# Loading a 0/1 adjacency as bfloat16 through GpSimd's casting transfers instead of as int32 through SyncE's queue

## The chip, the cores and the metric

One core of a Trainium2 chip runs one launch. The metric is the device time of that launch in microseconds (us), the median of several runs; every trace is one profiled execution on the same core. The engines are TensorE (PE, its weight loads PEld), VectorE (DVE), ScalarE (ACT), GpSimd (POOL) and SyncE (SP, which only issues transfers).

## The reference

Two graph attention layers over 8192 nodes with 64 features; both use the same 8192 x 8192 int32 matrix `adj` of zeros and ones.

```python
for W, a, slope in ((W0, a0, 0.2), (W1, a1, 0.01)):
    h  = maximum(layernorm(x), 0)
    Wh = h @ W                                        # 8192 x 64
    e  = leaky_relu((Wh @ a[:64]) + (Wh @ a[64:]).T, slope)
    e  = where(adj > 0, e, -huge)
    x  = x + elu(softmax(e, axis=1) @ Wh)
```

## The kernel before, in words

Rows of the result are worked on in 64 tiles of 128 nodes. A leaky ReLU is linear on either side of zero, so a tile's softmax product splits into two sums: over the neighbours where the score is positive ("steep") and where it is not ("shallow"). Each is a product of a 0/1 matrix with fixed values (`steep_values`, `shallow_values`), 64 matmuls of 128 columns of the adjacency at a time (`product`, L538).

The 0/1 matrices come in three steps. **Chunks**: a tile's 8192 columns are 8 chunks of 1024. For a chunk, ACT makes `sign` (score above the threshold or not, L353, bfloat16), and in layer 0 DVE makes `mask` from the loaded adjacency (`adj_in > 0`, L743, float8). **Packing**: PE packs 16 rows of either into the bits of a 16-bit word, with 8 matmuls of each kind per chunk (`pack_chunk`, L525), put between the products, one chunk after every 16 products. **Unpacking**: DVE reads the words (L787, L791), ands and xors them (L802, L805), and unpacks them with 8 shifts of 512 words for either matrix (`unpack`, L821) into `work`. The packed adjacency of all tiles stays in `packed_adj`, so layer 1 needs neither `adj_in` nor `mask`; it packs signs alone.

**Order.** Everything is written by hand with semaphores; each engine runs its own list in order. In the loop over tiles k, DVE makes masks of tile k + 1 (chunks 4 to 7) and of tile k + 2 (chunks 0 to 3), the unpackings of k and k + 1, and the epilogue of tile k - 1 (L851 to L861: add the partial sums, divide, add the mean for empty rows). POOL then finishes tile k - 1 (`rows`, L280 to L292: the two halves of the elu and the residual), ACT makes the exponential between (L412), and POOL stores the rows (L295) and loads the next tile's residual `x_in` (L275).

**The adjacency's transfers.** SP issues them (`load_adj`, L217 to L223; tile 0 at L250): 512 transfers of 128 rows of 4 KB, into 8 slots of `adj_in`. A slot is loaded again as soon as its mask has been made (the wait on `mask_ready`, L220). They wait behind the transfers of x, the weights and the thresholds in SP's list.

**Between the layers** `adj_in` and `mask` are used again as float32 scratch for layer 1's normalisation (`scratch`, L119, `small`, L126). SP waits there for the masks of all but the last four chunks (L240) and, part by part, for the stored rows of layer 0 (L246).

Of the kernel before, what the change touches and what calls it, by code (L numbers as in the profile page):

```python
# [55 lines left out]
def two_layer_graph_attention(nc, x, adj, W0, a0, W1, a1, identity_in, powers_in, out):  # L56
# [19 lines left out]
    with ExitStack() as ctx:  # L76
# [17 lines left out]
        adj_in = sb("adj_in", [P, ADJ_SLOTS, CHUNK], I32)  # L94
        mask = sb("mask", [P, MASK_SLOTS, CHUNK], FP8)
# [23 lines left out]
        for space in (packed[:].bitcast(F32), adj_in[:].rearrange("p a b -> p (a b)").bitcast(F32)):  # L119
# [6 lines left out]
        for space in (packed[:, 0:TILES * TW // 2].bitcast(F32), mask[:].rearrange("p a b -> p (a b)").bitcast(F32)):  # L126
# [86 lines left out]
        def _(sp):  # L213
# [3 lines left out]
            def load_adj(k):  # L217
                for c in range(CHUNKS):

                    sp.wait_ge(mask_ready, CHUNKS * k + (c - ADJ_SLOTS + 1))  # L220
                    sp.dma_start(adj_in[:, c % ADJ_SLOTS, :],
                                 adj[bass.ds(k * P, P), c * CHUNK:(c + 1) * CHUNK]
                                 ).then_inc(adj_loaded[c % ADJ_SLOTS], 16)  # L223

            for l, (W, a, _) in enumerate(LAYERS):
# [22 lines left out]
                if l == 0:  # L248
                    for c in range(CHUNKS):
                        sp.dma_start(adj_in[:, c, :], adj[0:P, c * CHUNK:(c + 1) * CHUNK]).then_inc(adj_loaded[c], 16)  # L250
# [9 lines left out]
                if l == 0:  # L260
                    with sp.Fori(1, TILES) as k:
                        load_adj(k)
# [3 lines left out]
        def _(pool):  # L266
            for l in range(2):
                src = x if l == 0 else x1
                dst = x1 if l == 0 else out

                def rows(k, first=False):
                    if not first:
                        pool.wait_ge(out_ready, l * TILES + k)
                    pool.nop(nofuse=True)
                    pool.dma_start(x_in[:], src[bass.ds(k * P, P), :]).then_inc(x_in_loaded, 16)  # L275

                    n = l * TILES + k
                    pool.wait_ge(epi, EPI_STEPS * (n + 1))
                    pool.nop(nofuse=True)
                    nc.gpsimd.tensor_scalar(e_mid[:, 1, :], e_mid[:, 0, :], 0.0, None, ALU.min).then_inc(neg_ready, 1)  # L280
                    nc.gpsimd.tensor_scalar(e_mid[:, 3, :], e_mid[:, 0, :], 0.0, -1.0, ALU.max, ALU.add  # L281
                                            ).then_inc(elu_step, 1)
                    pool.wait_ge(elu_step, 2 * n + 1)
                    pool.wait_ge(x_in_loaded, 16 * (n + 1))
                    pool.nop(nofuse=True)
                    nc.gpsimd.tensor_tensor(e_mid[:, 3, :], e_mid[:, 3, :], x_in[:], ALU.add).then_inc(elu_step, 1)  # L286
                    pool.wait_ge(elu_step, 2 * n + 2)
                    pool.wait_ge(exp_ready, n + 1)
                    if not (l == 0 and isinstance(k, int) and k == 0):
                        pool.wait_ge(out_stored, 16 * n)  # L290
                    pool.nop(nofuse=True)
# [653 lines left out]
```

## Time and profile before

| | |
|---|---|
| Time, median of 3 runs (lowest to highest) | 1521.12 us (1521.05 to 1522.78) |
| Span of the profiled execution | 1520.1 us |
| Busy: PE, DVE, ACT, POOL | 1340.8, 1301.2, 1271.4, 413.1 us |
| Transfers in all | 290.16 MB |
| Layer 0's loop over tiles, about | 85 to 850 us |
| Layer 1's loop over tiles, about | 930 to 1515 us |

The span runs from the first to the last instruction; the time of a run is about 1 us longer here. Times below are us from the span's start, unless marked ns. "Busy" is an engine's own time with an instruction. Matmuls are pipelined and their ends are modelled, so a matmul's or a weight load's start is more certain than its length; a distance between two starts is what to go by. The name behind an arrow in brackets is what ended an engine's idle time.

### The profile page before, as it was taken

How to read it: one execution, taken by the hardware profiler on the slowest of the kernel's cores; microseconds unless marked ns; L12 is line 12 of the kernel's file. 1: busy time of each engine (PE TensorE's matmuls, PEld its weight loads, DVE VectorE, ACT ScalarE, POOL GpSimd, SP SyncE). 2: the span in 40 equal slices, each digit the busy share in tenths (PEclk: the TensorE clock that was granted, in tenths of full speed). 3: DMA queues.
4: the chain of work that ended last, by engine and by line, in shares of the span. 5: the costliest groups of instructions: out<-in, count | busy, mean ns of one | idle time of the engine just before them, and what ended most of it. 6: DMA issues, size and time to landing. Idle time of an engine off the chain costs nothing.

```text
span 1520.1 us, 79027 instructions
## 1 busy us (share of the span) xinstructions
PE 1340.8 (88%) x28890; PEld 1311.3 (86%) x28890; DVE 1301.2 (86%) x4199; ACT 1271.4 (84%) x1765; POOL 413.1 (27%) x772
## 2 busy tenths in 40 slices
PE   3289999999999999999999646999999999999997
PEld 3179888888888888888888536999999999999997
DVE  7889999999999999999999986777777777777775
ACT  3578888788888888888888349999999999999994
POOL 0002333222233332222333200223332233323233
PEclk9589999999999999999999867999999999999999
DMA  6499999999999999999999220000000000000000
GB/s 170 167 335 356 354 349 353 346 351 356 351 352 349 350 351 346 356 351 353 351 349 347 66 112 4 7 7 7 7 8 8 7 7 7 8 8 7 7 7 10
DMA packets 100417, 290.16 MB, mean 191 GB/s; under 512 B 29984, under 2 KB 30240, under 8 KB 99872
## 3 DMA queue, kind: packets, MB, share of 16 engines
q1 hardware_dynamic: 92192, 281.32, 52.3%
q0 software_dynamic: 8192, 8.40, 1.6%
q8 instruction: 20, 0.33, 0.1%
q14 instruction: 13, 0.11, 0.0%
HBM read 285.41 MB, written 4.26 MB: 191 GB/s over the span
## 4 chain that ended last, share of the span: by engine, by line
PE 86%; issue 5%; DVE 4%; ACT 0%; POOL 0%; DVEq 0%; POOLq 0%; ACTq 0%
PE acc_steep L538 33%; PE acc_shallow L538 32%; PE pack L525 20%; PE feat L494 1%; DVE mask L597 0%; ACT sign L353 0%; DVE mask L607 0%; DVE adj_in L751 0%; DVE adj_in L715 0%; DVE adj_in L713 0%; DVE work L821 0%; DVE adj_in L617 0%; DVE adj_in L599 0%; PE turn L481 0%; DVE total L851 0%
## 5 line engine op out<-in xcount | busy, mean ns | idle before, releaser
L353 ACT ACTIVATE sign<-thresholds,s_row 128x1024 bf16<-128x1024 f32 x1024 | 1084.6, 1143 | 3.0 <-PE pack L525 3.0
L538 PE MATMUL acc_steep<-steep_values,work 128*128 128x130 f16 x8192 | 564.8, 220 | 13.4 <-DVE work L821 7.3
L538 PE MATMUL acc_shallow<-shallow_values,work 128*128 128x130 f16 x8192 | 559.0, 220 | 1.0 <-issue 1.0
L538 PEld LDWEIGHTS acc_steep<-steep_values,work 128*128 128x128 fp8e4 x8192 | 484.1, 97 | 17.4 <-issue 17.3
L538 PEld LDWEIGHTS acc_shallow<-shallow_values,work 128*128 128x128 fp8e4 x8192 | 480.7, 97 | 0.0
L525 PE MATMUL pack<-powers,sign 128*128 128x8 bf16 x8192 | 440.6, 166 | 13.2 <-ACT sign L353 8.9
L525 PEld LDWEIGHTS pack<-powers,sign 128*128 128x128 bf16 x8192 | 386.6, 96 | 13.9 <-issue 13.9
L743 DVE TENSOR_SCALAR mask<-adj_in 128x1024 fp8e4<-128x1024 int32 x512 | 339.8, 712 | 15.0 <-DVE e_mid L861 11.8
L525 PE MATMUL pack<-powers,mask 128*128 128x8 bf16 x4096 | 265.3, 166 | 68.3 <-issue 53.6
L280 POOL TENSOR_SCALAR e_mid<-e_mid 128x64 f32<-128x64 f32 x128 | 78.7, 615 | 904.8 <-DVE e_mid L861 904.8
L525 PEld LDWEIGHTS pack<-powers,mask 128*128 128x128 fp8e4 x4096 | 243.1, 96 | 88.6 <-issue 88.5
L821 DVE TENSOR_SCALAR work<-steep_words 128x512 uint16<-128x512 uint16 x1024 | 229.3, 293 | 0.0
L821 DVE TENSOR_SCALAR work<-shallow_words 128x512 uint16<-128x512 uint16 x1024 | 217.3, 284 | 0.2
L791 DVE TENSOR_SCALAR sign_words<-pack 128x256 uint16<-128x256 f32 x192 | 80.0, 417 | 28.7 <-PE pack L525 28.6
L392 ACT ACTIVATE sums<-acc_shallow,scale_c 128x65 f32<-128x65 f32 x64 | 20.2, 316 | 98.5 <-PE acc_shallow L538 98.5
L281 POOL TENSOR_SCALAR e_mid<-e_mid 128x64 f32<-128x64 f32 x128 | 99.0, 774 | 0.0
L832 DVE TENSOR_SCALAR sums<-acc_shallow,scale_c 128x65 f32<-128x65 f32 x64 | 18.4, 287 | 85.7 <-PE acc_shallow L538 85.7
L802 DVE TENSOR_TENSOR steep_words<-packed_adj,sign_words 128x512 uint16<-128x512 uint16 x128 | 54.6, 426 | 28.9 <-DVE sign_words L791 28.1
L851 DVE TENSOR_REDUCE total<-sums 128x65 f32<-128x260 f32 x128 | 76.9, 601 | 0.1
L292 POOL TENSOR_TENSOR x_out<-e_mid 128x64 f32<-128x64 f32 x128 | 58.8, 460 | 29.5 <-POOL e_mid L286 27.8
L286 POOL TENSOR_TENSOR e_mid<-e_mid,x_in 128x64 f32<-128x64 f32 x128 | 51.5, 402 | 30.8 <-POOL e_mid L281 28.8
L805 DVE TENSOR_TENSOR shallow_words<-packed_adj,steep_words 128x512 uint16<-128x512 uint16 x128 | 55.5, 433 | 4.4
(166 smaller groups left out, 782.1 us busy)
## 6 DMA issues: line engine op xcount, KB each, us to landing
adj_in<-in_adj SPq DMA_DIRECT2D x512, 512.0 KB, 5.0
thresholds<-threshold SPq DMA_DIRECT2D x4, 2048.0 KB, 9.4
x_in<-in_x POOLq DMA_DIRECT2D x64, 32.0 KB, 5.4
x_after_layer<-x_out POOLq DMA_DIRECT2D x64, 32.0 KB, 6.1
x_in<-x_after_layer POOLq DMA_DIRECT2D x64, 32.0 KB, 1.9
out_x<-x_out POOLq DMA_DIRECT2D x64, 32.0 KB, 1.8
packed_adj<-in_x SPq DMA_DIRECT2D x2, 512.0 KB, 5.4
adj_in<-x_after_layer SPq DMA_DIRECT2D x2, 512.0 KB, 5.8
```

What stands on the lines that cost most here:

```text
L280: nc.gpsimd.tensor_scalar(e_mid[:, 1, :], e_mid[:, 0, :], 0.0, None, ALU.min).then_inc(neg_ready, 1)
L281: nc.gpsimd.tensor_scalar(e_mid[:, 3, :], e_mid[:, 0, :], 0.0, -1.0, ALU.max, ALU.add).then_inc(elu_step, 1)
L292: nc.gpsimd.tensor_tensor(x_out[:], e_mid[:, 3, :], e_mid[:, 2, :], ALU.add).then_inc(out_ready, 1)
L353: nc.scalar.activation(sign[:, c % SIGN_SLOTS, :], thresholds[:, c * CHUNK:(c + 1) * CHUNK], ACT.Sign, bias=s_row[:, bass.ds(k, 1)]).then_ ...
L525: mm = pe.matmul(pack[half][:, kind, at * WORDS:(at + 1) * WORDS], tiles[:, c % slots, b * P:(b + 1) * P], powers[:], start=True, stop=True)
L538: mm = pe.matmul(acc[w][:, 0:values.shape[2] * C1], work[:, w, b, :], values[:, b, :, :].rearrange("p t c -> p (t c)"), start=(b == 0), st ...
L743: nc.vector.tensor_scalar(mask[:, c % MASK_SLOTS, :], adj_in[:, c % ADJ_SLOTS, :], 0.0, None, ALU.is_gt, saturate=False).then_inc(mask_rea ...
L791: nc.vector.tensor_scalar(sign_words[:, half * HW:(half + 1) * HW], pack[half][:, 1, :], float(2 ** BITS - 1), 0.5, ALU.add, ALU.mult).the ...
L802: nc.vector.tensor_tensor(steep_words[:], here, sign_words[:], ALU.bitwise_and).then_inc(split_step, 1)
L805: nc.vector.tensor_tensor(shallow_words[:], here, steep_words[:], ALU.bitwise_xor).then_inc(split_step, 1)
L821: ins = nc.vector.tensor_scalar(to[:, :, b * WORDS:(b + 1) * WORDS], words, shift, TWO_TWICE, op, ALU.bitwise_and)
L851: ins = nc.vector.tensor_reduce(total[:], sums[:, 0:parts, :].rearrange("p t c -> p c t"), AX.X, ALU.add)
```

## The change

The transfers of `adj` move from SP's queue to POOL's, and cast on the way: they read int32 from memory and write bfloat16. `adj_in` and `mask` are now both bfloat16, slices of one tile `landing`, so the mask instruction (same line of code) goes from 16-bit to 16-bit elements, and PE's weights for packing the mask are bfloat16 instead of float8. In return SP takes over the residual's loads and the stores of rows from POOL. POOL's list is written out new: the loads for tile k + 2 (chunks 4 to 6), then `rows` of tile k - 1, then the load of chunk 7 and of tile k + 3's first four chunks. In layer 0 the last two tiles' `rows` on SP stand between layer 1's third and fourth load of x, and SP now waits for all masks before the first of these.

```diff
-        adj_in = sb("adj_in", [P, ADJ_SLOTS, CHUNK], I32)
-        mask = sb("mask", [P, MASK_SLOTS, CHUNK], FP8)
+        landing = sb("landing", [P, 36 * 512], BF16)[:]
+        adj_in = landing[:, 0:ADJ_SLOTS * CHUNK].rearrange("p (a c) -> p a c", c=CHUNK)
+        mask = landing[:, ADJ_SLOTS * CHUNK:(ADJ_SLOTS + MASK_SLOTS) * CHUNK].rearrange("p (a c) -> p a c", c=CHUNK)
...
         @block.sync
-            def load_adj(k):
-                for c in range(CHUNKS):
-
-                    sp.wait_ge(mask_ready, CHUNKS * k + (c - ADJ_SLOTS + 1))
-                    sp.dma_start(adj_in[:, c % ADJ_SLOTS, :],
-                                 adj[bass.ds(k * P, P), c * CHUNK:(c + 1) * CHUNK]
-                                 ).then_inc(adj_loaded[c % ADJ_SLOTS], 16)
+            def rows(l, k):
+                src, dst = (x, x1) if l == 0 else (x1, out)
+                n = l * TILES + k
+                if not (l == 0 and isinstance(k, int) and k == 0):
+                    sp.wait_ge(out_ready, n)
+                sp.dma_start(x_in[:], src[bass.ds(k * P, P), :]).then_inc(x_in_loaded, 16)
+                sp.wait_ge(out_ready, n + 1)
+                sp.dma_start(dst[bass.ds(k * P, P), :], x_out[:]).then_inc(out_stored, 16)
...
-                    sp.wait_ge(mask_ready, CHUNKS * TILES - HALF_CHUNKS)
+                    sp.wait_ge(mask_ready, CHUNKS * TILES)
...
+                    if l == 1 and h == LAST:
+                        rows(0, TILES - 2)
+                        rows(0, TILES - 1)
...
         @block.gpsimd
+            def load_adj(k, *chunks):
+                for c in chunks:
+                    if not (isinstance(k, int) and k == 0):
+                        pool.wait_ge(mask_ready, CHUNKS * k + (c - ADJ_SLOTS + 1))
+                    pool.dma_start(adj_in[:, c % ADJ_SLOTS, :],
+                                   adj[bass.ds(k * P, P), c * CHUNK:(c + 1) * CHUNK]
+                                   ).then_inc(adj_loaded[c % ADJ_SLOTS], 16)
...
+            H = HALF_CHUNKS
+            load_adj(0, *range(CHUNKS))
+            load_adj(1, *range(CHUNKS))
...
+            def step_of(k, next2=True, next3=True):
+                if next2:
+                    load_adj(k + 2, H, H + 1, H + 2)
+                rows(0, k - 1)
+                if next2:
+                    load_adj(k + 2, H + 3)
+                if next3:
+                    load_adj(k + 3, *range(H))
...
+            with pool.Fori(2, TILES - 3) as k:
+                step_of(k)
```

POOL's loop over tiles of layer 0, before (the names are those of the tiles; ISA and REGISTER_ALU are waits and address arithmetic):

```order
L275 ISA
L275 DMA x_in<-in_x 128x64
L278 ISA
L280 TENSOR_SCALAR e_mid<-e_mid 128x64
L281 TENSOR_SCALAR e_mid<-e_mid 128x64
L283 ISA
L284 REGISTER_ALU
L286 TENSOR_TENSOR e_mid<-e_mid,x_in 128x64
L287 REGISTER_ALU
L290 REGISTER_ALU
L292 TENSOR_TENSOR x_out<-e_mid 128x64
L295 DMA x_after_layer<-x_out 128x64
```

The same loop of POOL in the changed kernel, from the third load ahead of `rows` to the first behind it:

```order
L278 DMA landing<-in_adj 128x1024
L284 REGISTER_ALU
L286 TENSOR_SCALAR e_mid<-e_mid 128x64
L287 TENSOR_SCALAR e_mid<-e_mid 128x64
L289 ISA
L290 REGISTER_ALU
L292 TENSOR_TENSOR e_mid<-e_mid,x_in 128x64
L293 REGISTER_ALU
L296 REGISTER_ALU
L298 TENSOR_TENSOR x_out<-e_mid 128x64
L278 ISA
```

Eight adjacency loads now stand in one round of the loop, three ahead of `rows` and five behind it; the load of `x_in` and the store of `x_out` are gone from it.

SP behind the thresholds of layer 0, before, the start of its loop over tiles:

```order
L259 DMA thresholds<-threshold 128x4096 x2
L261 UNCONDITIONAL_BRANCH
L261 ISA
L221 ISA
L221 DMA adj_in<-in_adj 128x1024
L220 REGISTER_ALU
```

SP at the same place in the changed kernel:

```order
L261 DMA thresholds<-threshold 128x4096 x2
L223 DMA x_in<-in_x 128x64
L225 DMA x_after_layer<-x_out 128x64
L264 UNCONDITIONAL_BRANCH
L223 ISA
L223 DMA x_in<-in_x 128x64
L224 REGISTER_ALU
L225 DMA x_after_layer<-x_out 128x64
```

Where SP issued eight adjacency loads for a tile it now issues one load and one store of rows.

## Rows read from the trace of the kernel before

**Rows 1.** Windows: stretch, length, then busy time and count by engine, clock, DMA.

```profile
core 0: us, PE busy (x) PEld busy (x) DVE busy (x) ACT busy (x) POOL busy (x), PEclk, DMA share, GB/s
5.00:10.00 5.00, 0.00 (x0) 0.00 (x0) 3.56 (x4) 0.91 (x1) 0.00 (x0) 1.00 1.34 218
...
84.00:95.00 11.00, 10.69 (x226) 10.25 (x225) 7.69 (x19) 6.86 (x8) 0.00 (x0) 0.74 1.02 403
108.00:840.00 732.00, 672.87 (x15469) 651.40 (x15467) 693.88 (x2053) 603.80 (x906) 223.48 (x361) 1.00 0.98 349
```

**Rows 2.** Timeline of DVE over one tile of layer 0: start, length, instruction, [idle before].

```profile
409.49 0.41 DVE L787 CAST packed_adj<-pack 128x256 f32 x1
...
411.26 1.76 DVE L821 TENSOR_SCALAR work<-steep_words 128x512 uint16<-128x512 uint16 x8
412.94 1.88 DVE L743 TENSOR_SCALAR mask<-adj_in 128x1024 fp8e4<-128x1024 int32 x3
...
418.95 2.76 DVE L743 TENSOR_SCALAR mask<-adj_in 128x1024 fp8e4<-128x1024 int32 x4 [0.19 <-DVE e_mid L861]
421.63 0.41 DVE L787 CAST packed_adj<-pack 128x256 f32 x1
```

**Rows 3.** Instructions grouped by line and shape: count, busy time, mean ns, idle before.

```profile
L743 DVE TENSOR_SCALAR mask<-adj_in 128x1024 fp8e4<-128x1024 int32 x512 | 339.8, 712 | 15.0 <-DVE e_mid L861 11.8 <-PE pack L525 1.8 <-issue 1.1
...
L525 PEld LDWEIGHTS pack<-powers,sign 128*128 128x128 bf16 x8192 | 386.6, 96 | 13.9 <-issue 13.9
...
L525 PEld LDWEIGHTS pack<-powers,mask 128*128 128x128 fp8e4 x4096 | 243.1, 96 | 88.6 <-issue 88.5
...
L762 DVE TENSOR_SCALAR shallow_values<-packed_adj 128x4096 f16<-128x4096 f32 x1 | 2.3, 2299 | 0.0
```

**Rows 4.** Timeline of PE's weight loads for products, layer 0.

```profile
403.54 0.94 PEld L538 LDWEIGHTS acc_steep<-steep_values,work 128*128 128x128 fp8e4 x16
...
406.21 0.94 PEld L538 LDWEIGHTS acc_steep<-steep_values,work 128*128 128x128 fp8e4 x16
```

**Rows 5.** Timeline of POOL: first, middle and last steady tile of layer 0; layer 1.

```profile
103.10 0.87 POOL L280 TENSOR_SCALAR e_mid<-e_mid 128x64 f32<-128x64 f32 x1 [100.91 <-DVE e_mid L861]
...
399.24 0.55 POOL L275 DMA_DIRECT2D x_in<-in_x  x1 [0.36 <-issue]
406.79 0.87 POOL L280 TENSOR_SCALAR e_mid<-e_mid 128x64 f32<-128x64 f32 x1 [7.01 <-DVE e_mid L861]
407.15 1.15 POOL L281 TENSOR_SCALAR e_mid<-e_mid 128x64 f32<-128x64 f32 x1
...
409.24 0.50 POOL L292 TENSOR_TENSOR x_out<-e_mid 128x64 f32<-128x64 f32 x1 [0.22 <-POOL e_mid L286]
...
843.75 0.89 POOL L280 TENSOR_SCALAR e_mid<-e_mid 128x64 f32<-128x64 f32 x1 [7.00 <-DVE e_mid L861]
...
1199.13 0.43 POOL L281 TENSOR_SCALAR e_mid<-e_mid 128x64 f32<-128x64 f32 x1
...
1207.86 0.38 POOL L280 TENSOR_SCALAR e_mid<-e_mid 128x64 f32<-128x64 f32 x1 [4.84 <-DVE e_mid L861]
...
1211.57 0.55 POOL L275 DMA_DIRECT2D x_in<-x_after_layer  x1 [0.42 <-issue]
1216.94 0.38 POOL L280 TENSOR_SCALAR e_mid<-e_mid 128x64 f32<-128x64 f32 x1 [4.83 <-DVE e_mid L861]
```

**Rows 6.** Transfers by kind: count, KB each, median us from issue to landing.

```profile
adj_in<-in_adj SPq DMA_DIRECT2D x512, 512.0 KB, 5.0
...
x_in<-in_x POOLq DMA_DIRECT2D x64, 32.0 KB, 5.4
...
x_in<-x_after_layer POOLq DMA_DIRECT2D x64, 32.0 KB, 1.9
```

**Rows 7.** Timeline at the start: SP's first adjacency loads, DVE's first wait.

```profile
6.37 1.22 DVE L597 TENSOR_REDUCE packed_adj<-packed_adj 128x16 f32<-128x1024 f32 x1 [4.99 <-DMA packed_adj<-in_x]
...
12.92 4.91 SPq L250 DMA_DIRECT2D adj_in<-in_adj  x8
```

More of the change, by code:

```diff
@@ L118, in two_layer_graph_attention @@
         scratch = []
-        for space in (packed[:].bitcast(F32), adj_in[:].rearrange("p a b -> p (a b)").bitcast(F32)):
+        for space in (packed[:].bitcast(F32), landing[:, 0:32 * 512].bitcast(F32)):
             end = space.shape[1]
@@ L125, in two_layer_graph_attention @@
         small = []
-        for space in (packed[:, 0:TILES * TW // 2].bitcast(F32), mask[:].rearrange("p a b -> p (a b)").bitcast(F32)):
+        for space in (packed[:, 0:TILES * TW // 2].bitcast(F32), landing[:, 32 * 512:].bitcast(F32)):
             space = space[:, space.shape[1] - 10 * BLOCKS - 2 * P:]
@@ L260, in _ @@
                 if l == 0:
-                    with sp.Fori(1, TILES) as k:
-                        load_adj(k)
+                    rows(0, 0)
+                    with sp.Fori(1, TILES - 2) as k:
+                        rows(0, k)
+                else:
+                    with sp.Fori(0, TILES) as k:
+                        rows(1, k)
+            sp.wait_ge(out_stored, 16 * 2 * TILES)
         @block.gpsimd
         def _(pool):
[L267 to L291, printed above, removed]
-                    nc.gpsimd.tensor_tensor(x_out[:], e_mid[:, 3, :], e_mid[:, 2, :], ALU.add).then_inc(out_ready, 1)
-                    pool.wait_ge(out_ready, n + 1)
-                    pool.nop(nofuse=True)
-                    pool.dma_start(dst[bass.ds(k * P, P), :], x_out[:]).then_inc(out_stored, 16)
-                if l == 1:
-                    pool.wait_ge(out_stored, 16 * TILES)
-                rows(0, first=(l == 0))
-                with pool.Fori(1, TILES) as k:
-                    rows(k)
@@ new lines, in rows @@
+            def rows(l, k):
+                n = l * TILES + k
+                pool.wait_ge(epi, EPI_STEPS * (n + 1))
+                pool.nop(nofuse=True)
+                nc.gpsimd.tensor_scalar(e_mid[:, 1, :], e_mid[:, 0, :], 0.0, None, ALU.min).then_inc(neg_ready, 1)
+                nc.gpsimd.tensor_scalar(e_mid[:, 3, :], e_mid[:, 0, :], 0.0, -1.0, ALU.max, ALU.add
+                                        ).then_inc(elu_step, 1)
+                pool.wait_ge(elu_step, 2 * n + 1)
+                pool.wait_ge(x_in_loaded, 16 * (n + 1))
+                pool.nop(nofuse=True)
+                nc.gpsimd.tensor_tensor(e_mid[:, 3, :], e_mid[:, 3, :], x_in[:], ALU.add).then_inc(elu_step, 1)
+                pool.wait_ge(elu_step, 2 * n + 2)
+                pool.wait_ge(exp_ready, n + 1)
+                if not (l == 0 and isinstance(k, int) and k == 0):
+                    pool.wait_ge(out_stored, 16 * n)
+                pool.nop(nofuse=True)
+                nc.gpsimd.tensor_tensor(x_out[:], e_mid[:, 3, :], e_mid[:, 2, :], ALU.add).then_inc(out_ready, 1)
@@ L305, in _ @@
+            step_of(1)
+            with pool.Fori(2, TILES - 3) as k:
+                step_of(k)
+            step_of(TILES - 3, next3=False)
+            step_of(TILES - 2, next2=False, next3=False)
+            step_of(TILES - 1, next2=False, next3=False)
+            rows(0, TILES - 1)
+            with pool.Fori(0, TILES) as k:
+                rows(1, k)
         @block.scalar
```

8 lines of the change are left out of this document (4 added, 4 removed).

## The prediction

> **What bounds the kernel now.** I read the windows first, because the shares of the whole span mix two layers. In layer 0's loop four resources are nearly full at once: of 732 us PE is busy 673, DVE 694, ACT 604, and the transfers take 98% at 349 GB/s [rows 1]. Shares alone can't say which of them sets the pace, so I go to one tile.
>
> POOL starts a tile's elu once per tile: the first at 103.10, the 62nd at 843.75 [rows 5]. That is 61 periods in 740.65 us, **12.14 us a tile**. DVE's list shows the same period, 409.49 to 421.63, and hardly a gap: the only wait at a mask in this tile is 0.19 us for DVE's own epilogue [rows 2]. Over all 512 masks the idle time ahead is 15.0 us, 11.8 of it that same wait, none of it a transfer [rows 3]. So DVE sets the period, though its share is only 95%: the rest is its own waits between dependent steps. The transfers look full, but nobody waits for them in the loop; an adjacency load lands 5.0 us after its issue [rows 6], with most of a tile in hand.
>
> PE is next. Between 403.54 and 406.21 it does two rounds of 16 products and 16 packing matmuls without a gap, 1.335 us a round [rows 4]. A tile has 8 rounds: PE needs **10.68 us**. Layer 1, which packs 64 matmuls fewer in a tile, has a period of 9.08, from 1207.86 to 1216.94 [rows 5]; the difference of 1.60 us is 25 ns for each of them. So 10.68 is what PE takes when nothing holds it up, and in layer 0 it loses 1.46 us a tile to DVE. ACT takes 604/732 of 12.14, 10.0 us [rows 1].
>
> **The change, part by part.**
>
> *Masks.* An instruction takes 712 ns for 1024 elements, 32-bit in and 8-bit out; one with 4096 elements, 32-bit in, 16-bit out, takes 2299 [rows 3]. The slope is 1587/3072, 0.517 ns an element, with some 183 ns fixed. Eight unpacking shifts of 512 16-bit elements take 1.76 us [rows 2], about 0.21 each when they follow one another; at 0.517 ns their elements alone would take 0.265. So 16-bit in and out runs faster, about twice: half the slope gives 0.132, which with a start-up of 0.08 fits the 0.21. A mask with 16 bits on both sides then saves 1024 x 0.258, **0.264 us**, and a tile's eight save 2.11. The lower bound is zero, if the comparison doesn't get that rate; nothing says so. DVE would need 12.14 - 2.11, 10.0 us. Against that, POOL's issues may hold DVE up, by nothing or by one shift each (0.21, 1.7 for eight); POOL issues `x_in` inside the eight shifts (at 399.24, where one period before 411.26 is 399.12), and those take the 1.76, so I stay near zero with 0.06 each, 0.5 in all. DVE ends between 10.0 and 10.5, **below PE's 10.68**.
>
> *PE's weights for packing.* The mask becomes bfloat16. Sign is bfloat16 and loads in 96 ns, mask in float8 in 96 [rows 3]: no cost. More SBUF is no cost either.
>
> *The transfers.* A tile still reads 128 x 8192 x 4 bytes, 4.19 MB, with 0.07 for rows in and out: 4.26 MB. No casting transfer is in the trace. If reading sets its rate, the nearest rows are the 403 GB/s that the plain loads reach while the loop fills (84 to 95) and the 349 that the loop asks for [rows 1]: 10.57 to 12.2 us a tile. I take the upper rate, since that row shows the queue pushed, the other only what DVE lets through. That leaves PE's 10.68 just above it.
>
> *POOL's list.* It loses two issues a tile and gets eight. An issue of 128 rows takes 0.55 us, with 0.36 idle ahead of it [rows 5]: 0.91, if the descriptors go by rows and not by bytes, which I take since the next rows to it are of the same 128 rows. Eight take 7.3. `rows` takes 2.95, from 406.79 to the end of the last addition at 409.74 [rows 5]. POOL needs some 10.2 us; with 0.36 more around `rows`, 10.6. That is **as much as PE**. POOL also waits in order: a load that waits for its mask holds back `rows` behind it, and with that the exponential on ACT. The loads stand in the order of DVE's masks, and the last one ahead of `rows` waits for the mask ahead of the epilogue, so the order itself doesn't block. A load that is 2 us late has some 3 us to spare, since 10.9 less 5.0 for landing is 5.9.
>
> With PE, transfers and POOL between 10.57 and 10.7 and no slack between them, I put the period at **10.9**, between 10.68 (PE undisturbed) and 11.3 (POOL at its rows' full gaps plus a wait of 0.7). 61 x (12.14 - 10.9) is **75.6 us**.
>
> *The start.* Eight loads of tile 0 now leave POOL from about 1.5 us; before, they left SP at 12.92, behind x [rows 7]. DVE's first instruction waits 4.99 us for x, which comes in small rows at 218 GB/s [rows 1, 7], and all of layer 0's preparation hangs on it. At worst x waits for all eight: 4.19 MB at 403 GB/s, 10.4 us; at best nothing. Both share the queues' engines, so I take the middle, **+5**.
>
> *Between the layers.* SP waits for four more masks, then issues three loads, then the rows of tiles 62 and 63. Their `x_in` leaves a few us later than it did. One tile's work on DVE stands between the last mask and the first use of x, so I take **+1**, with 0 and +5 as bounds: 5 is the landing of a load under load [rows 6].
>
> *Layer 1 and the end.* PE sets layer 1's 9.08; POOL and SP stand beside it. Moving its row transfers to SP costs nothing as long as PE covers it.
>
> Sum: 1520.1 - 75.6 + 5 + 1 = 1450.5 for the span. The median stands 1.0 above the span, so **1451.5**.
>
> **The rivals.**
>
> *POOL becomes the bound (slower).* POOL's own operations in layer 0 run beside DVE's masks, and L281 takes 1.15 us there against 0.43 in layer 1 [rows 5]: 0.72 more, so the two do get in each other's way. If every issue paid that, it would cost 1.63, eight 13.0, with `rows` and its gap 16.4 a tile: 61 x 4.2 is 256 more, with the start **1783**. At half the price 13.5 a tile, 1610. It decides from (12.14 - 3.3)/8 = 1.1 us an issue. Against it: the issue at 399.24 lies inside DVE's eight shifts and takes 0.55, like the one at 1211.57 in layer 1 [rows 5]. For it: that `x_in` lands after 5.4 us in layer 0, 1.9 in layer 1 [rows 6], though plain loads there take 5.0 as well, so the crowd explains it. The Trainium skill, "SBUF — State Buffer", section "SBUF: two separate sides", states this mechanism as a rule: while VectorE runs in a mode that takes both ports, GpSimd can't write descriptors, and it advises SyncE's queue instead. By its section "A bandwidth-pool intuition that's wrong" a transfer of 620 ns becomes 3100, which as an estimate would make eight 24.8 us and the kernel about 2500. The row at 399.24 doesn't agree. Chance 0.11.
>
> *The cast is slow (slower).* If casting halves the rate, or brings it to the 218 GB/s of the small rows [rows 1], a tile takes 19.5 us: 61 x 7.4 is 451, **1978**. It decides from 4.26 MB / 12.14, 351 GB/s. Nothing in the trace speaks for or against; eight slots are loaded ahead, but that covers no lasting shortage. Chance 0.09.
>
> *The transfers bind earlier.* 98% busy at 349 GB/s may mean that the loop stands near the limit, and a second queue's descriptors take a bit more: at 365 GB/s 11.67 a tile, 28.7 gained, **1498**. Chance 0.14, of which 0.04 end within 0.2% of before.
>
> *The mask doesn't get faster.* DVE stays at 12.14 and the start costs 6: **1527**. The unpacking's rate speaks against it. Chance 0.04.
>
> **How the numbers follow.** The forecast has 0.62, from 1432 (period 10.68, no cost at the start) to 1485 (11.3, and 15 lost at start and between the layers). With the third rival up to 1521 and the fourth at 1527 that makes 0.80, so the range is 1432 to 1530. About 0.2%, 3 us, is what a measurement of this kernel tells from no change. Faster: 0.62 + 0.10, **0.72**; within: **0.04**; slower: 0.11 + 0.09 + 0.04, **0.24**.
>
> **What would show it.** In the changed kernel's profile a mask should take 0.42 to 0.46 us; POOL's elu should come every 10.7 to 11.3 us; DVE should wait at masks for PE; an adjacency load's issue on POOL should take 0.5 to 0.7 us; the DMA rate in the loop should be 375 to 400 GB/s; and DVE's first instruction should start 2 to 8 us later. Issues over 1.1 us mean the first rival, a rate below 350 GB/s with DVE waiting for transfers the second. The prediction is wrong if any queue takes more than 12.1 us a tile.

## The result, and the profile after

The changed kernel takes **1475.0 us** (three runs, 1460.96 to 1475.81) where the kernel before takes 1521.12 (1521.05 to 1522.78): a ratio of 0.967, 95% interval 0.961 to 0.9725, 46 us faster. Two later measurements of the same kernel gave 1469.48 (1464.15 to 1475.13) and 1468.87 (1467.16 to 1473.16). The forecast was 1451.5, in a range of 1432 to 1530: the direction holds, the size is 23.5 us short. The profiled run lies near the top of the changed kernel's twelve runs, whose median is 1469.8, so a part of that shortfall is scatter.

The two profiled spans are 1520.1 and 1473.3 us. POOL's first elu of each tile divides them into four parts; its rows of after answer to [rows 5].

POOL's timeline in the changed kernel: first elu, one steady tile, and the end of layer 0.

```profile
112.08 0.60 POOL L286 TENSOR_SCALAR e_mid<-e_mid 128x64 f32<-128x64 f32 x1 [1.07 <-DVE e_mid L884]
...
397.46 0.60 POOL L286 TENSOR_SCALAR e_mid<-e_mid 128x64 f32<-128x64 f32 x1 [0.73 <-DVE e_mid L884]
...
400.69 0.32 POOL L298 TENSOR_TENSOR x_out<-e_mid 128x64 f32<-128x64 f32 x1 [1.70 <-ACT e_mid L435]
401.27 2.54 POOL L278 DMA_DIRECT2D landing<-in_adj  x4 [0.27 <-issue]
...
408.26 0.60 POOL L286 TENSOR_SCALAR e_mid<-e_mid 128x64 f32<-128x64 f32 x1 [0.73 <-DVE e_mid L884]
...
791.70 0.62 POOL L286 TENSOR_SCALAR e_mid<-e_mid 128x64 f32<-128x64 f32 x1 [6.55 <-DVE e_mid L884]
...
809.12 0.32 POOL L292 TENSOR_TENSOR e_mid<-e_mid,x_in 128x64 f32<-128x64 f32 x1 [7.53 <-DMA x_in<-in_x]
...
811.97 0.37 POOL L286 TENSOR_SCALAR e_mid<-e_mid 128x64 f32<-128x64 f32 x1 [2.03 <-DVE e_mid L884]
```

| part of the span, us | before | after | change | forecast |
|---|---|---|---|---|
| to the first elu | 103.10 | 112.08 | +8.98 | +5 |
| 61 periods, to the 62nd elu | 740.65 | 679.62 | -61.0 | -75.6 |
| 62nd to 64th elu | 16.43 | 20.27 | +3.84 | +1 |
| behind the 64th elu | 659.92 | 661.33 | +1.4 | 0 |
| sum | 1520.1 | 1473.3 | -46.8 | -69.6 |

**The mask** does what was forecast. It is the row of L766 in the groups of after (count, busy time, mean ns of one, idle time before it and what ended it); the other rows are POOL's issues, the packing's weights and POOL's last addition.

```profile
L278 POOL DMA_DIRECT2D landing<-in_adj x512 | 307.2, 602 | 226.2 <-DVE landing L766 151.6 <-issue 55.4 <-POOLq L952 0.8
...
L548 PEld LDWEIGHTS pack<-powers,landing 128*128 128x128 bf16 x4096 | 246.6, 96 | 27.4 <-issue 27.2
...
L766 DVE TENSOR_SCALAR landing<-landing 128x1024 bf16<-128x1024 bf16 x512 | 204.9, 437 | 65.2 <-DMA landing<-in_adj 38.5 <-PE pack L548 12.5 <-DVE e_mid L884 11.6
...
L298 POOL TENSOR_TENSOR x_out<-e_mid 128x64 f32<-128x64 f32 x128 | 51.1, 399 | 113.1 <-ACT e_mid L435 94.8 <-POOL e_mid L292 15.0 <-DVE landing L766 3.3
```

A mask is 437 ns instead of 712 [rows 3], and the packing's weights still load in 96. New is the idle time ahead of the masks: 38.5 us until a transfer has landed, where before none was ended by a transfer.

**PE sets the pace now**, when it is let. Its weight loads for products, and one of its waits, in the changed kernel (compare [rows 4]):

```profile
398.97 0.94 PEld L561 LDWEIGHTS acc_shallow<-shallow_values,work 128*128 128x128 fp8e4 x16
...
402.98 0.94 PEld L561 LDWEIGHTS acc_shallow<-shallow_values,work 128*128 128x128 fp8e4 x16
404.37 0.95 PEld L561 LDWEIGHTS acc_steep<-steep_values,work 128*128 128x128 fp8e4 x16
...
409.72 0.94 PEld L561 LDWEIGHTS acc_shallow<-shallow_values,work 128*128 128x128 fp8e4 x16
...
426.80 0.10 PEld L548 LDWEIGHTS pack<-powers,landing 128*128 128x128 bf16 x1 [1.20 <-issue]
...
428.78 1.55 PEld L561 LDWEIGHTS acc_steep<-steep_values,work 128*128 128x128 fp8e4 x16
430.85 1.61 PEld L561 LDWEIGHTS acc_steep<-steep_values,work 128*128 128x128 fp8e4 x16
432.86 0.94 PEld L561 LDWEIGHTS acc_steep<-steep_values,work 128*128 128x128 fp8e4 x16
```

Eight rounds, 398.97 to 409.72, take 10.75: seven of 1.335 to 1.35 and one of 1.39 at the change from shallow to steep. Forty-two of the 61 periods are 11.2 us or less, most of them 10.7 to 10.9. The other 19 make the mean 11.14; two of these, 12.47 and 12.41, are followed by 9.41 and 9.33 and cost little. The next rows show what a long one is. DVE's timeline in the changed kernel, one good tile and the waits of a bad one (compare [rows 2]):

```profile
397.48 1.24 DVE L766 TENSOR_SCALAR landing<-landing 128x1024 bf16<-128x1024 bf16 x3 [0.19 <-DVE e_mid L884]
...
401.21 1.80 DVE L844 TENSOR_SCALAR work<-steep_words 128x512 uint16<-128x512 uint16 x8
402.94 1.10 DVE L766 TENSOR_SCALAR landing<-landing 128x1024 bf16<-128x1024 bf16 x3
...
408.27 1.33 DVE L766 TENSOR_SCALAR landing<-landing 128x1024 bf16<-128x1024 bf16 x3 [0.19 <-DVE e_mid L884]
410.41 0.43 DVE L766 TENSOR_SCALAR landing<-landing 128x1024 bf16<-128x1024 bf16 x1 [0.81 <-DMA landing<-in_adj]
...
420.75 0.43 DVE L766 TENSOR_SCALAR landing<-landing 128x1024 bf16<-128x1024 bf16 x1 [0.77 <-DMA landing<-in_adj]
422.57 0.43 DVE L766 TENSOR_SCALAR landing<-landing 128x1024 bf16<-128x1024 bf16 x1 [1.39 <-DMA landing<-in_adj]
...
426.31 1.08 DVE L766 TENSOR_SCALAR landing<-landing 128x1024 bf16<-128x1024 bf16 x3
```

A wait of 0.81 us at the fourth mask behind the epilogue is still covered. The two of 0.77 and 1.39 in the later tile aren't. They push back everything behind them in DVE's list, the unpacking and then the masks from 426.31. PE stands 1.20 us until 426.80, where it packs the first of these; the row names no releaser, but that mask is the one it packs, and it ends at 426.73. PE's next rounds take 2.07 and 2.01 us instead of 1.335. Windows of the changed kernel say why (length, busy time and count of PE, PEld, DVE, ACT, POOL, then clock, DMA share, GB/s):

```profile
core 0: us, PE busy (x) PEld busy (x) DVE busy (x) ACT busy (x) POOL busy (x), PEclk, DMA share, GB/s
116.00:755.00 639.00, 627.49 (x14668) 623.15 (x14666) 545.03 (x1950) 570.62 (x858) 373.23 (x688) 0.99 1.09 193
...
397.00:408.00 11.00, 11.00 (x264) 11.00 (x262) 10.01 (x35) 10.18 (x16) 6.05 (x12) 1.00 1.11 198
429.00:432.00 3.00, 3.00 (x43) 3.00 (x41) 2.63 (x10) 3.00 (x4) 2.82 (x6) 0.50 1.10 194
```

The granted clock, 1.00 in the good tile (its upper level, 2.4 GHz), is 0.50 from 429 to 432 (the lower, 1.2 GHz), behind the 1.20 us in which PE stood. So late transfers in one tile make two long tiles: the elu at 419.10 is followed by periods of 12.14 and 12.15, 2.8 us over two of 10.75, more than twice PE's stall. The same happens behind the longest wait, 2.71 us at 679.60: periods of 12.98 and 13.19, and three PE rounds of 2.1 to 2.2. The clock falls in four places of the loop. Summed over windows of 10 us from 110 to 800, the missing share is worth 8.5 us of full clock; by this estimate it is some third of the 23.6 us by which the 61 periods exceed 61 x 10.754, the period of the kernel with half the bytes below.

**Why the transfer is late** is in POOL's rows above. The three masks from 397.48 to 398.72 and the one behind them free four slots. Their loads leave POOL only from 401.27, because POOL's last addition waits 1.70 us for ACT's exponential at 400.69 and they stand behind it. The first of these slots is wanted again at 408.27, 7.0 us after its issue. The fourth load leaves some 1.9 us behind the first, at 403.2; DVE is ready for it at 409.6 and waits until 410.41. Transfers of the changed kernel (KB written, median us from issue to landing):

```profile
landing<-in_adj POOLq DMA_DIRECT2D x512, 256.0 KB, 6.9
...
packed_adj<-in_x SPq DMA_DIRECT2D x2, 512.0 KB, 15.2
```

A landing takes 6.9 us, 5.0 before [rows 6]. Against 7.0, and 6.4 for the fourth, nothing is left. The GB/s of the windows count the bytes written, half of those read: 4.26 MB a tile in 11.14 us is 382 GB/s read.

**The start.** DVE, SP and POOL in the changed kernel:

```profile
14.95 1.22 DVE L620 TENSOR_REDUCE packed_adj<-packed_adj 128x16 f32<-128x1024 f32 x1 [13.68 <-DMA packed_adj<-in_x]
...
1.78 14.05 SPq L252 DMA_DIRECT2D packed_adj<-in_x  x3
...
1.36 4.48 POOL L278 DMA_DIRECT2D landing<-in_adj  x8 [0.79 <-POOLq L952]
```

DVE starts 8.58 us later than at 6.37 [rows 7]. SP needs 14.05 us to issue three loads of x while POOL's eight are under way, and x lands after 15.2 us. The packets, MB and busy share of the two queues between 8 and 14 us, POOL's first, then SP's:

```profile
q0 software_dynamic: 597, 1.09, 95.8%
q1 hardware_dynamic: 581, 0.15, 17.7%
```

The two queues move about equally many packets, but a packet of x is one row of 256 bytes, and one of the loads a row of 4 KB (2 KB written).

**Between the layers** POOL waits 7.53 us for tile 62's `x_in` (809.12 above). SP's rows there:

```profile
798.11 3.93 SPq L252 DMA_DIRECT2D landing<-x_after_layer  x3
802.08 4.77 SPq L223 DMA_DIRECT2D x_in<-in_x  x1
```

The load stands behind the weights and three loads of layer 1's x.

### The profile page after: what moved, and what is told of

Same layout as the page of the kernel before. It is cut to its first block, busy times and chain, and to the rows that moved or that the text cites. A ratio compares the mean times of both kernels' runs of the same rounds, so it can differ in the third digit from the quotient of the medians.

```text
span 1473.3 us, 78905 instructions
## 1 busy us (share of the span) xinstructions
PE 1328.2 (90%) x28890; PEld 1316.2 (89%) x28890; DVE 1172.8 (80%) x4199; ACT 1268.3 (86%) x1765; POOL 518.5 (35%) x1028
## 3 DMA queue, kind: packets, MB, share of 16 engines
HBM read 285.41 MB, written 4.26 MB: 197 GB/s over the span
## 4 chain that ended last, share of the span: by engine, by line
PE 87%; DVE 3%; issue 1%; SPq 0%; ACT 0%; DMA 0%; POOL 0%; DVEq 0%; POOLq 0%; ACTq 0%
PE acc_steep L561 34%; PE acc_shallow L561 33%; PE pack L548 19%; PE feat L517 1%; DMA x_in<-in_x 0%; ACT sign L376 0%; DVE landing L630 0%; DVE landing L774 0%; DVE landing L738 0%; DVE landing L736 0%; DVE landing L640 0%; SPq L252 0%; PE turn L504 0%; DVE work L844 0%; DVE landing L622 0%
## 5 line engine op out<-in xcount | busy, mean ns | idle before, releaser
L561 PEld LDWEIGHTS acc_steep<-steep_values,work 128*128 128x128 fp8e4 x8192 | 489.2, 98 | 11.0 <-issue 9.8
L278 POOL DMA_DIRECT2D landing<-in_adj x512 | 307.2, 602 | 226.2 <-DVE landing L766 151.6
L548 PE MATMUL pack<-powers,landing 128*128 128x8 bf16 x4096 | 265.7, 166 | 23.6 <-ACT sign L376 12.5
L548 PEld LDWEIGHTS pack<-powers,landing 128*128 128x128 bf16 x4096 | 246.6, 96 | 27.4 <-issue 27.2
L286 POOL TENSOR_SCALAR e_mid<-e_mid 128x64 f32<-128x64 f32 x128 | 61.3, 479 | 571.3 <-DVE e_mid L884 571.2
L766 DVE TENSOR_SCALAR landing<-landing 128x1024 bf16<-128x1024 bf16 x512 | 204.9, 437 | 65.2 <-DMA landing<-in_adj 38.5
L298 POOL TENSOR_TENSOR x_out<-e_mid 128x64 f32<-128x64 f32 x128 | 51.1, 399 | 113.1 <-ACT e_mid L435 94.8
L287 POOL TENSOR_SCALAR e_mid<-e_mid 128x64 f32<-128x64 f32 x128 | 66.1, 516 | 0.0
## 6 DMA issues: line engine op xcount, KB each, us to landing
packed_adj<-in_x SPq DMA_DIRECT2D x2, 512.0 KB, 15.2
```

The costliest lines, as they stand in the source:

```text
L278: pool.dma_start(adj_in[:, c % ADJ_SLOTS, :], adj[bass.ds(k * P, P), c * CHUNK:(c + 1) * CHUNK]).then_inc(adj_loaded[c % ADJ_SLOTS], 16)
L298: nc.gpsimd.tensor_tensor(x_out[:], e_mid[:, 3, :], e_mid[:, 2, :], ALU.add).then_inc(out_ready, 1)
L548: mm = pe.matmul(pack[half][:, kind, at * WORDS:(at + 1) * WORDS], tiles[:, c % slots, b * P:(b + 1) * P], powers[:], start=True, stop=True)
L561: mm = pe.matmul(acc[w][:, 0:values.shape[2] * C1], work[:, w, b, :], values[:, b, :, :].rearrange("p t c -> p (t c)"), start=(b == 0), st ...
L766: nc.vector.tensor_scalar(mask[:, c % MASK_SLOTS, :], adj_in[:, c % ADJ_SLOTS, :], 0.0, None, ALU.is_gt, saturate=False).then_inc(mask_rea ...
```

## The experiments

All runs in one table: medians (lowest to highest), the ratio to the kernel before on the same chip, and the parts of the profiled span by POOL's elu as above.

| run | time, us | ratio, 95% interval | first elu | mean period | 62nd to 64th |
|---|---|---|---|---|---|
| changed kernel again | 1469.48 (1464.15-1475.13) | 0.964, 0.962-0.966 | 110.96 | 11.145 | 20.07 |
| cast, but mask as float8 | 1545.56 (1544.0-1546.01) | 1.015, 1.013-1.017 | 112.96 | 12.269 | 19.07 |
| POOL's queue, no cast | 1551.38 (1550.07-1552.18) | 1.019, 1.017-1.021 | 113.79 | 12.376 | 20.16 |
| first loads behind x | 1459.17 (1454.82-1462.71) | 0.958, 0.956-0.959 | 101.16 | 11.104 | 21.39 |
| three loads ahead of the addition | 1456.97 (1456.66-1458.58) | 0.957, 0.955-0.959 | 111.61 | 10.864 | 20.95 |
| half of the adjacency | 1441.24 (one run) | none | 101.65 | 10.754 | 20.16 |
| tile 62's load earlier | 1465.26 (1461.49-1466.2) | 0.962, 0.960-0.963 | 111.08 | 11.020 | 19.66 |
| SP's order between the layers | 1465.49 (1465.2-1469.57) | 0.963, 0.962-0.965 | 111.97 | 11.076 | 16.52 |
| changed kernel, third time | 1468.87 (1467.16-1473.16) | 0.966, 0.964-0.967 | 112.14 | 11.046 | 19.22 |
| three edits | 1443.94 (1442.33-1448.54) | 0.949, 0.947-0.950 | 102.47 | 10.880 | 19.02 |
| three edits, SP's order | 1442.61 (1441.64-1443.47) | 0.948, 0.946-0.949 | 101.46 | 10.842 | 16.77 |

The changed kernel as it is, for the level beside three of the edits (no cast, first loads behind x, three loads ahead of the addition):

> The changed kernel once more, as the level for the other runs on the same chip. Its times lay at 1461 to 1476 us, and 20 of its 61 tile periods in layer 0 were longer than 11.2 us where the plain ones took 10.75 to 10.85. If that scatter comes from transfers that now and then arrive late, the times scatter again within 1455 to 1480. If it belonged to that one stretch of runs, they agree within 3 us.

Its parts repeat those of the table above within 1.3 us, so they are the kernel's own. Its four times scatter over 11 us again, as expected of transfers that come late now and then. (Exactly 19 of the first profile's 61 periods exceed 11.2; a twentieth stands at 11.20.)

### What the gain is: the mask's type or the transfers

**No cast, on POOL's queue.** Everything of the change but the types:

```diff
-        landing = sb("landing", [P, 36 * 512], BF16)[:]
...
+        adj_in = sb("adj_in", [P, ADJ_SLOTS, CHUNK], I32)
+        mask = sb("mask", [P, MASK_SLOTS, CHUNK], FP8)
...
```

> The changed kernel's queues and order, but the transfers don't cast: int32 lands, and the mask goes from 32 to 8 bits as before. Theory (the gain is DVE's shorter masks, and the change of queues alone brings none): period 12.1 to 12.3 us, first elu near 112, time 1521 + 9 at the start + 5 between the layers, 1528 to 1540 us. Rival (the gain comes from the queue, or from the rows' transfers on SP): period under 11.8, time under 1515 us.

Its masks and its adjacency transfers:

```profile
L765 DVE TENSOR_SCALAR mask<-adj_in 128x1024 fp8e4<-128x1024 int32 x512 | 340.1, 712 | 19.7 <-DVE e_mid L883 11.6 <-DMA adj_in<-in_adj 5.1 <-PE pack L547 1.7
```

```profile
adj_in<-in_adj POOLq DMA_DIRECT2D x512, 512.0 KB, 6.1
```

It is 29.2 us slower than the kernel before beside it. Against the profile of before, 10.7 of that are the start, 61 x 0.234 = 14.3 the loop and 3.7 the stretch between the layers. So moving the queue by itself is a loss, and a larger one than expected (1528 to 1540 us); the loop's share of it stays unexplained. Of the longer landing, 1.1 of the 1.9 us come without any cast (6.1 against 5.0).

**Cast, but the mask written as float8.**

```diff
-        mask = landing[:, ADJ_SLOTS * CHUNK:(ADJ_SLOTS + MASK_SLOTS) * CHUNK].rearrange("p (a c) -> p a c", c=CHUNK)
+        mask = landing[:, ADJ_SLOTS * CHUNK:ADJ_SLOTS * CHUNK + MASK_SLOTS * CHUNK // 2].bitcast(FP8).rearrange("p (a c) -> p a c", c=CHUNK)
```

> The changed kernel with casting transfers, but the mask is written as float8, as before (in bytes of the same tile): 16 bits in, 8 bits out. Theory (only 16 bits on both sides make the mask shorter, and that is the whole gain): a mask takes 0.70 to 0.72 us, the period is 12.2 to 12.5 us, the time 1535 to 1555 us. Rival (narrower transfers bring the gain): period under 11.6, time under 1505 us.

```profile
L766 DVE TENSOR_SCALAR landing<-landing 128x1024 fp8e4<-128x1024 bf16 x512 | 340.0, 712 | 19.1 <-DVE e_mid L884 11.6 <-DMA landing<-in_adj 4.5 <-PE pack L548 1.7
```

The group of masks shows 712 ns, to the nanosecond what it is from int32, and the kernel is 22 us slower than before. A narrower input alone gives the mask nothing, and with 32 bits in and 16 out an instruction of 4096 elements takes 2299 ns [rows 3], 0.56 each. The gain comes with 16 bits on *both* sides, 437 ns or 0.43 each, and is worth some 76 us (1545.56 against 1469), 61 x (12.269 - 11.145) = 68.6 of them in the loop. The Trainium skill, "VectorE: DVE Perf Modes", section "What auto-detection actually checks", asks for every tensor of the instruction to be 16-bit for its fastest mode; these two rows agree with it. A casting transfer lands after 6.2 us in this kernel, hardly later than the 6.1 of the uncast one at about the same period, so the rest up to 6.9 goes with the faster loop rather than with the cast alone.

### The start

**POOL's first loads wait for x.**

```diff
+            for h in range(LAST):
+                pool.wait_ge(x_loaded[h], 16)
             load_adj(0, *range(CHUNKS))
```

> The changed kernel, but POOL's first adjacency load waits until the first three parts of x have landed. Theory (tile 0's eight loads crowd out x at the start): DVE's first instruction starts at 6 to 7 us instead of 14.95, the first elu at 103 to 104 instead of 112.08, and the time falls by 8 to 10 us against the changed kernel. Rival (the start is late because SP's queue issues more slowly beside POOL's, or the loop needs tile 0's early loads): DVE's start stays above 12, or the gain is given back before the first elu, time within 3 us.

DVE's and POOL's first rows in that kernel:

```profile
6.08 1.22 DVE L622 TENSOR_REDUCE packed_adj<-packed_adj 128x16 f32<-128x1024 f32 x1 [4.81 <-DMA packed_adj<-in_x]
...
12.59 4.48 POOL L278 DMA_DIRECT2D landing<-in_adj  x8 [12.03 <-DMA packed_adj<-in_x]
```

The first elu falls from 110.96 to 101.16, under the 103.10 of before, and the time by 10.3 us beside the changed kernel on the same chip. SP issues its three loads of x in 3.92 us there instead of 14.05. What cost the start was the crowd of POOL's first eight loads around x, and tile 0's masks don't need these loads that early.

### The loop

**Three loads ahead of POOL's last addition,** and so ahead of its wait for ACT:

```diff
...
                 nc.gpsimd.tensor_tensor(e_mid[:, 3, :], e_mid[:, 3, :], x_in[:], ALU.add).then_inc(elu_step, 1)
+                for tile, chunk in between:
+                    load_adj(tile, chunk)
                 pool.wait_ge(elu_step, 2 * n + 2)
...
-                rows(0, k - 1)
-                if next2:
-                    load_adj(k + 2, H + 3)
+                rows(0, k - 1, ([(k + 2, H + 3)] if next2 else []) + ([(k + 3, 0), (k + 3, 1)] if next3 else []))
                 if next3:
-                    load_adj(k + 3, *range(H))
+                    load_adj(k + 3, 2, 3)
```

> The changed kernel, but three of the five adjacency loads behind POOL's last addition of a tile stand ahead of it (the addition waits 1.6 us a tile for ACT's exponential, and the loads wait behind it). Theory A (loads are issued too late because of POOL's order): the idle time ahead of masks that ends with a transfer falls from 38.5 to under 10 us, the mean period from 11.14 to 10.8, the time by 15 to 22 us. Theory B (the transfers' engines are at their rate): the loads land later after an earlier issue, idle time and period stay within 10%, the time within 5 us.

POOL in a steady tile of it, and its group of masks:

```profile
408.68 1.88 POOL L278 DMA_DIRECT2D landing<-in_adj  x3
410.57 0.39 POOL L300 TENSOR_TENSOR x_out<-e_mid 128x64 f32<-128x64 f32 x1
```

```profile
L766 DVE TENSOR_SCALAR landing<-landing 128x1024 bf16<-128x1024 bf16 x512 | 200.2, 435 | 30.2 <-DVE e_mid L884 11.6 <-DMA landing<-in_adj 9.7 <-PE pack L548 6.2
```

The loads now fill the time in which POOL waited for the exponential, and the addition at 410.57 comes with no wait. DVE's idle time for transfers falls from 38.5 us (36.0 in the run beside it) to 9.7, the long periods from 19 to 8, the mean period to 10.864, and the time by 12.5 us, less than the 15 to 22 expected. So the wait inside `rows` was what made the loads late.

**Half of every chunk transferred,** so half of the adjacency is left out:

```diff
-                    pool.dma_start(adj_in[:, c % ADJ_SLOTS, :],
-                                   adj[bass.ds(k * P, P), c * CHUNK:(c + 1) * CHUNK]
+                    pool.dma_start(adj_in[:, c % ADJ_SLOTS, 0:CHUNK // 2],
+                                   adj[bass.ds(k * P, P), c * CHUNK:c * CHUNK + CHUNK // 2]
...
```

> The changed kernel, but every adjacency transfer reads and writes the first half of its 1024 columns only; the rest of the slots holds zeros from one memset at the start, so half of the adjacency is left out of the result. The number of transfers, POOL's list and the other engines' work stay. Theory (with all loads issued in POOL's order, what stretches a fifth of the tiles is that a load takes 6.8 us to land): landing under 5 us, no waits of masks for transfers, mean period 10.7 to 10.8, no period but isolated ones above 11.2. Rival (POOL's list or DVE holds the loop up): mean period stays above 11.0.

Windows of its loop:

```profile
116.00:755.00 639.00, 638.92 (x15213) 638.82 (x15211) 576.33 (x2025) 588.95 (x893) 371.84 (x709) 1.00 0.71 103
```

With the order of POOL's list as in the changed kernel, but a landing of 4.2 us, DVE waits only 1.3 us in all for transfers, PE is busy 638.92 of 639 us (627.49 in the changed kernel) at a clock of 1.00, and the period is 10.754. That is PE's floor, and the transfers' lateness, with the lower clock behind PE's stalls, makes the difference to 11.14. POOL's issues, 559 ns here, are as many as in the changed kernel, and the loop reaches PE's floor with them. It starts early too (first elu 101.65; here POOL also waits until SBUF is cleared), so its time isn't the worth of the bytes alone.

### Between the layers

**Tile 62's load ahead of the weights and of layer 1's x.**

```diff
                 if l == 1:
+                    sp.wait_ge(out_ready, TILES - 2)
+                    sp.dma_start(x_in[:], x[(TILES - 2) * P:(TILES - 1) * P, :]).then_inc(x_in_loaded, 16)
                     sp.wait_ge(mean_done, 1)
...
-                        rows(0, TILES - 2)
+                        sp.wait_ge(out_ready, TILES - 1)
+                        sp.dma_start(x1[(TILES - 2) * P:(TILES - 1) * P, :], x_out[:]).then_inc(out_stored, 16)
```

> The changed kernel with one edit between the layers: the residual's load for tile 62 is issued ahead of layer 1's weights and first three loads of x. Theory (POOL's wait of 7.6 us for that load, behind 1.8 MB of x, costs 3 to 5 us): the wait is gone, the 62nd to 64th elu take 16 to 17 us instead of 20, the time falls by 3 to 5 us. Rival (the wait is covered): the time stays within 2 us.

POOL's wait for `x_in` of tile 62 falls from 7.5 to 0.17 us, as it should, and yet the stretch only to 19.66, where 16 to 17 was expected; the changed kernel's third measurement has 19.22 without the edit. SP's and DVE's rows show the wait that took its place:

```profile
790.73 4.70 SPq L255 DMA_DIRECT2D landing<-x_after_layer  x3
```

```profile
795.82 1.22 DVE L623 TENSOR_REDUCE landing<-landing 128x16 f32<-128x1024 f32 x1 [3.66 <-DMA landing<-x_after_layer]
```

DVE, which makes the epilogues of the last tiles too, now waits 3.66 us for layer 1's first load of x. SP issues it behind a store that waits for POOL, tile 62's load and the weights.

**SP's list in another order:** tile 61's load and the weights first, then two loads of layer 1's x, then the store of tile 61, tile 62's load, the third load of x and the rest.

```diff
                 if l == 1:
+                    sp.wait_ge(out_ready, TILES - 3)
+                    sp.dma_start(x_in[:], x[(TILES - 3) * P:(TILES - 2) * P, :]).then_inc(x_in_loaded, 16)
...
+                    if l == 1 and h == LAST - 1:
+                        sp.wait_ge(out_ready, TILES - 2)
+                        sp.dma_start(x1[(TILES - 3) * P:(TILES - 2) * P, :], x_out[:]).then_inc(out_stored, 16)
+                        sp.dma_start(x_in[:], x[(TILES - 2) * P:(TILES - 1) * P, :]).then_inc(x_in_loaded, 16)
...
```

> The changed kernel with SP's list between the layers written in another order: the loads of tile 61 and the weights first, then layer 1's first two loads of x, and the store of tile 61, the load of tile 62 and the rest behind them. Theory (after POOL's wait for tile 62 is gone VectorE still waits 3.7 us for layer 1's first load of x, which stands behind a store and the weights on SP's queue): the stretch from the 62nd to the 64th elu falls from 20 us to 16 or 17, no wait of VectorE for that load is left, and the time is 3 to 5 us below the changed kernel at the same mean period. Rival (what costs the stretch is the casting loads themselves, the last rounds of layer 0 against layer 1's loads): the stretch stays at 19 us or more and the time within 2 us of the changed kernel.

> The changed kernel as it is, beside the two others on the same chip, for the level that they are compared with: 1461 to 1475 us by its earlier runs, first elu at 111 to 112 us, mean period 11.1, 62nd to 64th elu 20.

POOL's elu of tiles 61 and 63 in the kernel with the new order:

```profile
787.59 0.61 POOL L293 TENSOR_SCALAR e_mid<-e_mid 128x64 f32<-128x64 f32 x1 [7.29 <-DVE e_mid L891]
...
804.11 0.37 POOL L293 TENSOR_SCALAR e_mid<-e_mid 128x64 f32<-128x64 f32 x1 [5.90 <-DVE e_mid L891]
```

The stretch is 16.52 us, as before the change (16.43), and the time 3.4 us under that of the changed kernel beside it, at nearly the same mean period. The two kernels' times overlap, so the stretch shows this better than the time. The cost between the layers is the order of SP's list.

### The edits together

The first loads behind x, the three loads ahead of the addition and tile 62's earlier load; then the same with SP's new order in the place of the last:

> The changed kernel with the two edits of the runs before (x ahead of the adjacency at the start; three loads ahead of POOL's last addition) and a third: the residual's load for tile 62 is issued ahead of layer 1's weights and first three loads of x, where it stood behind them. Theory (the three losses lie in three stretches and add up): start 10 us, loop 13 to 17 us, between the layers 3 to 5 us earlier than the changed kernel's 1469.5, so 1438 to 1446 us. Rival (they overlap, or what is saved at the start is lost in the loop): above 1449 us.

> All together: three loads of the adjacency ahead of POOL's last addition of a tile, the first load of the adjacency behind the three loads of x, and SP's list between the layers in the order of the run before. Theory: the terms add up, first elu at 102 us, mean period 10.9, 62nd to 64th elu 16 to 17: 1436 to 1444 us, 2 or 3 below the version with the earlier load of tile 62 (1443.94). Rival: the loads between the layers are hidden anyway once the last rounds run faster, and the time is 1444 or more.

The first is at 1443.94; the second, at 1442.61, is the fastest here that uses the whole adjacency, 79.8 us below the kernel before and 26.3 below the changed kernel on the same chip. Its loop in windows:

```profile
116.00:755.00 639.00, 636.79 (x15113) 636.03 (x15111) 571.93 (x2006) 585.76 (x887) 384.21 (x708) 1.00 1.11 199
```

PE is busy 636.79 of 639 us, and the period of 10.842 is 0.09 above that with half the bytes, while the transfers read 4.26 MB / 10.842 = 393 GB/s. Of the 2.3 us that SP's order took from the stretch (19.02 to 16.77) the medians show 1.3, no more than the runs of the first version scatter; that the two differ is not settled.

## Why the prediction was right, and where it fell short

**Right.** DVE was the bound and the mask what it could give back: 0.275 us each, 0.264 forecast. PE is next: eight rounds of 10.75, 10.68 forecast; what was missed is the 0.06 at the change between shallow and steep. An issue of 128 rows on POOL's queue costs about the same whatever their bytes: 0.55 us for `x_in`'s 256-byte rows [rows 5], a median of 550 ns and a mean of 602 for the adjacency's 4 KB rows. A casting transfer keeps the rate of a plain one by the bytes it reads: 382 GB/s in the changed kernel, 393 in the fastest, 375 to 400 forecast. Layer 1 lost 1.4 us, forecast at nothing.

**Too small: the loop, by 14.6 us** (61 x (11.14 - 10.9)) in the profiled run, by 8.9 in the third measurement's profile (11.046). Two steps failed. "So the order itself doesn't block" looked at the waits for masks in POOL's list and passed over the other wait in `rows`, the one for ACT's exponential. In the kernel before, POOL's last addition hardly met that wait (the tiles between 100 and 845 us):

```profile
L292 POOL TENSOR_TENSOR x_out<-e_mid 128x64 f32<-128x64 f32 x61 | 30.2, 496 | 14.5 <-POOL e_mid L286 13.1 <-ACT e_mid L412 1.3
```

In the changed kernel it waits for ACT in 58 of layer 0's 64 tiles, 94.8 us in all and in most tiles 1.5 to 1.7, because the exponential starts later behind the elu (2.69 us, 397.46 to 400.15, against 1.72, 406.79 to 408.51, before) and POOL's own steps ahead of the addition are shorter. Five loads now stand behind it. The forecast took `rows` over from the trace of before, at 2.95 us. And "some 3 us to spare" set a landing of 5.0 us against 10.9: it lands after 6.9, and the load leaves more than 3 us after its slot is free. The forecast had DVE waiting at masks for PE; it waits 12.5 us for PE and 38.5 for transfers. The moved loads take 17 us off the loop (61 x (11.145 - 10.864); the medians show 12.5), and half the bytes bring it to PE's floor. The clock that falls behind PE's stalls, some third of the loop's loss, had no term in the forecast.

**Too small: the start.** 8.98 us against 5 at the middle of 0 to 10.4. The upper bound, x behind all eight loads, was nearly the case: the loads of x are small rows on another queue, got about one packet for each of POOL's, and so hardly a share of the bytes. The bound had been worked out and then halved without a row for the half.

**Too small: between the layers,** 3.84 against 1. Not the masks' wait but the order of SP's list was the price: the forecast knew that tile 62's load stands behind three loads, and took it for a few us that one tile's work would hide.

**The rivals.** A slow cast did not come, nor a mask that gets no faster. Nor did POOL become the bound through its issues, but some of them are held up, which the one row at 399.24 didn't show. Most aren't: four, from 401.27 to 403.81, lie on DVE's eight shifts and three masks (401.21 to 404.04) and take 0.53 to 0.64 each. But 14 of the 512 take 1.4 to 2.1 us. One of them, and what DVE does meanwhile:

```profile
427.35 2.12 POOL L278 DMA_DIRECT2D landing<-in_adj  x1 [2.06 <-DVE landing L766]
```

```profile
427.32 1.70 DVE L844 TENSOR_SCALAR work<-shallow_words 128x512 uint16<-128x512 uint16 x8
428.93 0.42 DVE L766 TENSOR_SCALAR landing<-landing 128x1024 bf16<-128x1024 bf16 x1
```

All 14 lie on the shallow shifts and the mask right behind them, and each ends some 0.1 us after that mask (here 429.47 against 429.35). The trace of before has one too, on masks and shifts from 789.11 to 793.22:

```profile
789.36 3.99 POOL L295 DMA_DIRECT2D x_after_layer<-x_out  x1 [3.38 <-issue]
```

The rule of the Trainium skill that the prediction weighed, "SBUF — State Buffer", section "SBUF: two separate sides", that GpSimd can't write descriptors while VectorE holds both ports, agrees with these issues and not with the many that pass under the same shifts; what decides between them no run here shows. The 14 add some 19 us to POOL's list over the loop, 0.3 a tile; what they cost the kernel isn't separated from the rest. That the transfers bind earlier is the rival that came nearest, but through the moment of the issue, not through the rate.

## What to carry to other kernels

Here VectorE gained from a narrower type only when input and output both had 16 bits, so the cast that a transfer makes is worth what the operation behind it then gains: here everything, since the queue and the cast alone were a loss of 22 to 29 us. When transfers move to an engine that also computes, read its list for *every* wait that they now stand behind, not only for those of their own, and put them ahead of the one that waits for another engine. Look at what the first transfers of the new queue crowd out at the start: one wait for x was worth 10 us.

## What the runs showed of the hardware

- Transfers of 4 KB rows from one queue nearly shut out those of 256-byte rows from another: between 8 and 14 us the two moved 597 and 581 packets, one row each. x landed after 15.2 us, and SP took 14.05 us to issue three loads. With the big loads held back SP took 3.92, and DVE had its first part at 6.08.
- Most of POOL's issues pass under DVE's short 16-bit instructions in 0.53 to 0.64 us; 14 of 512 took 1.4 to 2.1 and ended only some 0.1 us after the last of a series of these.
- The same int32 transfers land later from POOL's queue than from SP's: 6.1 against 5.0 us, at about the same pace.
- A casting transfer of half the written bytes keeps the transfer engines no less busy: share 1.09 at 382 GB/s read; before, 0.98 at 349.
- A stall of PE of 1.2 us was followed by a granted clock of 0.50 from 429 to 432 us and by rounds of 2.07 and 2.01 us instead of 1.335: the stall cost more than twice its length. In the kernel before PE loses 1.46 us a tile to DVE at a clock of 1.00 [rows 1].
- Open: in the changed kernel POOL stands 2.66 us ahead of the loads at 671.03 without a wait that the profile names, and the longest periods (12.98 and 13.19) follow. It stands so at 519.57 too, and every kernel here with the loads on POOL has two or three such pauses of 1.6 to 4.5 us, at nearly the same few tiles. With half the bytes there are three, and the mean period is 10.754 even so. Nothing was tried on it.
